# A graph layer with routed experts: routing and a column copy placed elsewhere, unserialised scatter-adds, and a block end without GpSimd's drain

## The edit

Routing on VectorE is split in two: `choose` keeps the first five operations (probabilities and the comparison with the highest), `count` has the other eight. They stood in slot 2 between the scores and the picks of quad i+3; now `choose` ends slot 3 and `count` ends slot 4. `highest` goes from the middle of slot 4 to the end of slot 7. `places` (TensorE) and `settle` (VectorE) go from slot 3 to slot 6 (slot 5 in the last round). ScalarE's column copy `cols_take` of slot 2 is done ahead of `gives`, not behind it. The scatter-adds of one expert's four chunks no longer wait for each other, only for all four of them before the next expert's; empty places get a far index that the bounds check drops, not a spare row. The last chunk of the last expert is done in two halves of 128 columns. Both blocks are opened with `no_gpsimd_drain=True`.

```diff
-        block = ctx.enter_context(nc.Block())
+        block = ctx.enter_context(nc.Block(no_gpsimd_drain=True))
...
     def choose(self, d, n):
...
         own.link(d.tensor_tensor(shown, probs, self.widen(self.best, w), ALU.is_lt))
+
+    def count(self, d, n):
+        lo, hi = self.BATCHES[n]
+        w, own = hi - lo, Own(d, self.own, self.links(n) + 6)
...
         own.link(d.scalar_tensor_tensor(out=shown, in0=shown, scalar=float(EXPERTS), in1=number, op0=ALU.mult, op1=ALU.add))
         own.link(d.tensor_reduce(pick, shown, AX.X, ALU.min))
         own.link(d.tensor_tensor(hot, number, self.widen(self.pick, w), ALU.is_equal))
...
+        def settled(r):
+
+            return 6 if r + 1 < NR else 5
...
-                if k == 3 and r >= 4:
+                if k == settled(r) and r >= 4:
                     route.places(t, r - 4)
...
-                if at == (2, True):
+                if at == (2, "gives"):
                     pairs.cols_take(a, r)
...
+                side_work(r, k, "gives")
                 if real(i + 1):
                     gives(i + 1, k + 1)
                 side_work(r, k, True)
...
-                if at == (2, False) and r >= 4:
+                if at == (3, True) and r >= 4:
                     route.choose(d, r - 4)
+                if at == (4, True) and r >= 4:
+                    route.count(d, r - 4)
+                if at == (7, True) and r >= 3:
+                    d.wait_ge(pairs.logit_done, r - 2 if first else r - 1)
+                    route.highest(d, r - 3)
...
-                    if r + 1 < NR:
-                        d.wait_ge(pairs.logit_done, r - 2)
-                        route.highest(d, r - 3)
-                if k == 3 and r >= 4:
+                if k == settled(r) and r >= 4:
                     route.settle(d, r - 4)
...
+    def pieces(e, c):
+        return ((0, D),) if (e, c) != (EXPERTS - 1, CT - 1) else ((0, D // 2), (D // 2, D))
...
                     g.indirect_dma_start(out_rows, bass.IndirectOffsetOnAxis(ap=target[0:n, h, c:c + 1], axis=0),
-                                         ans[0:n, h, c, :], None, compute_op=ALU.add).then_inc(x.added, 16)
-                    g.wait_ge(x.added, 16 * (CT * e + c + 1))
+                                         ans[0:n, h, c, :], None, bounds_check=REAL_TILES * P - 1, oob_is_err=False,
+                                         compute_op=ALU.add).then_inc(x.added, 16)
+                g.wait_ge(x.added, 16 * CT * (e + 1))
...
-        with nc.Block() as block:
+        with nc.Block(no_gpsimd_drain=True) as block:
```

More of the change, by code:

```diff
@@ L929, in __init__ @@
         self.pos, self.off = b("pos", [P, self.WIDEST]), b("off", [P, self.WIDEST])
-        self.put, self.spare, self.warm = b("put", [P, TILES], i32), b("spare", [P, 1]), b("warm", [P, 1])
+        self.put, self.warm = b("put", [P, TILES], i32), b("warm", [P, 1])
         self.own, self.shifted, self.exped, self.hot_ready, self.place_done, self.put_ready, self.moved = (sem("r_" + name) for name in self.SIGNALS)
@@ L938, in constants @@
         g.iota(self.v["send_all"][:, :, D + 1:DS], [[P, TILES], [0, 1]], base=1, channel_multiplier=1,
-               allow_small_or_imprecise_dtypes=True).then_inc(done, 1)
-        g.iota(self.spare[:, :], [[1, 1]], base=REAL_TILES * P + 1, channel_multiplier=1,
                allow_small_or_imprecise_dtypes=True).then_inc(done, 1)
@@ L967, in choose @@
         w, own = hi - lo, Own(d, self.own, self.links(n) + 1)
-        shown, probs, hot = self.shown[:, 0:w, :], self.probs[:, 0:w, :], self.hot[:, 0:w, :]
-        best, sums, pick, number = self.best[:, 0:w], self.sums[:, 0:w], self.pick[:, 0:w], self.number[:, 0:w, :]
+        shown, probs = self.shown[:, 0:w, :], self.probs[:, 0:w, :]
+        best, sums = self.best[:, 0:w], self.sums[:, 0:w]
         d.wait_ge(self.exped, n + 1)
@@ L976, in choose @@
         own.link(d.tensor_tensor(shown, probs, self.widen(self.best, w), ALU.is_lt))
+    def count(self, d, n):
+        lo, hi = self.BATCHES[n]
+        w, own = hi - lo, Own(d, self.own, self.links(n) + 6)
+        shown, hot, best = self.shown[:, 0:w, :], self.hot[:, 0:w, :], self.best[:, 0:w]
+        pick, number = self.pick[:, 0:w], self.number[:, 0:w, :]
         own.link(d.scalar_tensor_tensor(out=shown, in0=shown, scalar=float(EXPERTS), in1=number, op0=ALU.mult, op1=ALU.add))
@@ L1495, in slot @@
                     pairs.logit(d, r - 2)
-                    d.wait_ge(pairs.logit_done, r - 1)
-                    route.highest(d, r - 3)
                 if real(i - 1):
@@ L1513, in _ @@
                 route.choose(d, NR - 4)
+                route.count(d, NR - 4)
                 for c in range(2):
@@ L1543, in _ @@
                 route.choose(d, NR - 3)
+                route.count(d, NR - 3)
                 route.settle(d, NR - 3, banks[2])
@@ L1952, in _ @@
                     route.choose(d, n)
+                    route.count(d, n)
                     route.settle(d, n)
@@ L2050, in _ @@
                 number_ = rows[:, h, :, D + 1]
-                own.link(d.tensor_scalar(empty[:, h, :], number_, 0.0, route.spare[:, 0:1], ALU.is_equal, ALU.mult))
+                own.link(d.tensor_scalar(empty[:, h, :], number_, 0.0, float(FAR), ALU.is_equal, ALU.mult))
                 own.link(d.scalar_tensor_tensor(out=target[:, h, :], in0=number_, scalar=-1.0, in1=empty[:, h, :],
@@ L2055, in _ @@
                     n = LIVE[c]
[L2056 to L2066, removed]
-                        own.rest(idle)
-                        own.link(d.copy_predicated(one, over[0:n, :], row[0:n, :]))
+                    for k, (lo, hi) in enumerate(pieces(e, c)):
+                        d.wait_ge(x.y_done, CT * e + c + 1 + k)
+                        one, high = ans[0:n, h, c, lo:hi], over[0:n, lo:hi]
+                        d.tensor_tensor(one, banks[4 + (c + k) % 2][0:n, lo:hi], x.b2[0:n, h, lo:hi], ALU.add).then_inc(x.ans_ready, 1)
+                        d.wait_ge(x.ans_ready, CT * e + c + 1 + k)
+                        own.link(d.tensor_scalar(one, one, rows[0:n, h, c, D:D + 1], None, ALU.mult))
+                        own.link(d.tensor_tensor(high, one, one, ALU.not_equal))
+                        own.rest(idle)
+                        own.link(d.copy_predicated(one, high, zero_row[0:n, lo:hi]))
+                        for row, limit, op in ((top_row, BIG, ALU.is_gt), (low_row, -BIG, ALU.is_lt)):
+                            own.link(d.tensor_scalar(high, one, limit, None, op))
+                            own.rest(idle)
+                            own.link(d.copy_predicated(one, high, row[0:n, lo:hi]))
                     d.sem_inc(x.guarded, 1)
@@ L2107, in _ @@
                     n = LIVE[c]
[L2108 to L2114, removed]
+                    for k, (lo, hi) in enumerate(pieces(e, c)):
+                        ready(t, x.ans_ready, CT * e + c + k - 1)
+                        for f in range(FC):
+                            if c == 0:
+                                t.wait_ge(x.m_ready, FC * e + f + 1)
+                            last = nc.tensor.matmul(banks[4 + (c + k) % 2][0:n, lo:hi], mid[:, f, c * P:c * P + n], x.w2[h][:, f, lo:hi],
+                                                    start=(f == 0), stop=(f == FC - 1))
+                        last.then_inc(x.y_done, 1)
                     if c == 1 and e + 1 < EXPERTS:
```

## The computation

```python
xn = _layernorm(x)
q, k, v = x_norm @ Wq.T + bq, x_norm @ Wk.T + bk, x_norm @ Wv.T + bv      # 3125 x 256
dk, dv = silu(edge_attr @ Wdk.T + bdk), silu(edge_attr @ Wdv.T + bdv)     # 53125 x 256
attn = silu(sum(q[dst] * k[src] * dk, axis=1)) * cosine_cutoff(edge_weight)
agg  = segment_sum(v[src] * dv * attn[:, None], dst)
x = x + (xn + agg @ Wo.T + bo) + mix(xn)

h = _layernorm(x)
probs = softmax(h @ gate_w + gate_b)                # 8 experts
idx, prb = argmax(probs), its probability
pos  = running number of the row within its expert - 1;  kept = pos < 489
buf[idx, pos] = h                                   # dropped where not kept
y = relu(buf @ w1 + b1) @ w2 + b2                   # 256 -> 1024 -> 256, per expert
x = x + nan_to_num(y[idx, pos] * prb * kept, nan=0, posinf=1e4, neginf=-1e4)
```

## Where the time went without the edit

| | before |
|---|---|
| time, median of 3 (lowest to highest) | 1292.87 us (1292.28 to 1293.1) |
| the profiled execution: its own time, its span | 1290.83 us, 1288.9 us |
| TensorE busy | 1132.1 us, 88% of the span |
| VectorE busy | 883.0 us, 69% |
| GpSimd busy | 628.3 us, 49% |
| ScalarE busy | 604.8 us, 47% |
| mean granted TensorE clock | 0.947 of full speed |
| chain that ended last | PE 56%, DVE 14%, ACT 6%, issue 4%, DMA 4% |

### One profiled run, no edit

One profiled execution on the slowest core, in us unless ns is written; L12 is line 12 of the kernel. 1 busy time (PEld: TensorE's weight loads), 2 busy tenths in 40 slices (PEclk: granted clock), 3 DMA queues, 4 the chain that ended last, 5 costly groups with the idle time before them and its releaser, 6 DMA issues.

```text
span 1288.9 us, 19286 instructions
## 1 busy us (share of the span) xinstructions
PE 1132.1 (88%) x5726; PEld 702.1 (54%) x5726; DVE 883.0 (69%) x2544; ACT 604.8 (47%) x1480; POOL 628.3 (49%) x593
## 2 busy tenths in 40 slices
PE   5999969999989797979798888989888659999994
PEld 4777735555546364646454555545545437766663
DVE  4877657878787868686868787878777614555443
ACT  2454336656565555565646465646465321212220
POOL 2443476666665657575747475746465102222221
PEclk9999979999999898999989899989899869999998
DMA  9664367777776667585757576757575413345521
GB/s 271 221 231 156 126 189 222 198 205 219 223 220 196 197 193 207 165 225 162 222 160 214 174 211 179 214 167 212 175 201 179 158 38 102 102 106 125 152 40 16
DMA packets 134537, 224.63 MB, mean 174 GB/s; under 512 B 31134, under 2 KB 87140, under 8 KB 134424
## 3 DMA queue, kind: packets, MB, share of 16 engines
q0 software_dynamic: 38960, 114.71, 32.5%
q1 hardware_dynamic: 95464, 108.61, 27.7%
HBM read 191.25 MB, written 33.69 MB: 175 GB/s over the span
## 4 chain that ended last, share of the span: by engine, by line
PE 56%; DVE 14%; ACT 6%; issue 4%; DMA 4%; DVEq 1%; POOL 1%; SPq 0%; POOLq 0%; ACTq 0%
PE bank L1181 9%; PE bank L2103 8%; PE bank L2112 8%; PE bank L731 7%; PE bank L1197 6%; DVE arena L1430 5%; PE bank L740 4%; PE bank L1180 4%; DVE arena L1436 3%; PE bank L1205 3%; PE bank L710 2%; DMA arena<-kv_table,f_idx 2%; ACT f_give L1323 2%; PE bank L1189 1%; DMA f_row<-in_dst_row 1%
## 5 line engine op out<-in xcount | busy, mean ns | idle before, releaser
L1143 POOL DMA_INDIRECT arena<-kv_table,f_idx x416 | 472.1, 1135 | 318.6 <-PE bank L1197 152.2
L1331 ACT ACTIVATE f_dkv<-bank 128x512 f32<-128x512 f32 x416 | 225.0, 593 | 138.7 <-PE bank L1181 138.3
L1430 DVE TENSOR_TENSOR arena<-arena,f_dkv 128x2048 f32<-128x2048 f32 x104 | 237.2, 2281 | 19.2 <-DMA arena<-kv_table,f_idx 16.6
L1181 PE MATMUL bank<-w_side,f_attr 64*128 64x512 f32 x832 | 222.2, 610 | 0.0
L1197 PE MATMUL bank<-arena,f_give 128*64 128x256 f32 x832 | 125.1, 424 | 34.0 <-DVE f_agg_turned L1424 28.9
L1436 DVE CUSTOM_DVE_ANT_0 arena<-bank,arena 128x256 f32<-128x256 f32 x416 | 151.7, 421 | 3.6
L2035 POOL DMA_INDIRECT out_rows<-x_ans,x_target x32 | 51.5, 1609 | 191.0 <-DVEq L2069 98.5
L1323 ACT ACTIVATE f_give<-f_give,f_gate 128x64 f32<-128x64 f32 x416 | 110.0, 344 | 20.6 <-DVE f_gate L1416 20.6
L2112 PE MATMUL bank<-arena,x_mid 128*128 128x256 f32 (+1 forms) x512 | 113.0, 379 | 0.0
L2103 PE MATMUL bank<-x_cols,arena 128*128 128x489 f32 x256 | 107.9, 580 | 0.7 <-ACT x_cols L2076 0.7
L2112 PEld LDWEIGHTS bank<-arena,x_mid 128*128 128x128 f32 (+1 forms) x512 | 94.5, 186 | 18.1 <-issue 3.5
(11 more groups left out here) (232 smaller groups left out, 1722.7 us busy)
## 6 DMA issues: line engine op xcount, KB each, us to landing
f_row<-in_dst_row SPq DMA_DIRECT2D x52, 504.0 KB
arena<-in_e_w SPq DMA_DIRECT2D x16, 1024.0 KB, 7.0
f_attr<-in_attr_pair SPq DMA_DIRECT2D x52, 256.0 KB
arena<-kv_table,f_idx POOLq DMA_INDIRECT x416, 4.4
f_window<-parts_table SPq DMA_DIRECT2D x104, 63.0 KB
kv_table<-n_kv SPq DMA_DIRECT2D x25, 256.0 KB, 2.0
parts_table<-n_parts SPq DMA_DIRECT2D x25, 192.0 KB, 1.9
slots<-n_zeros SPq DMA_DIRECT2D x16, 258.0 KB, 4.1
```

What stands on the lines that cost most here:

```text
L1143: g.indirect_dma_start(kv[:, (place % RING) * QUAD + j, :], None, kv_table, bass.IndirectOffsetOnAxis(ap=idx[:, (place // 2) % RING, (plac ...
L1181: nc.tensor.matmul(out_, attr[part, (n // 2) % 2, at:at + P], w[part, :], start=False, stop=True).then_inc(proj_done, 1)
L1331: a.activation(dkv[:, (n % 2) * QUAD + j, :], banks[PROJ_BANKS[j]][:, :], ACT.Silu).then_inc(silu_done, 1)
L1430: d.tensor_tensor(here, here, dkv[:, (n % 2) * QUAD:(n % 2 + 1) * QUAD, :], ALU.mult).then_inc(mul_done, 1)
```

## Forecast, written ahead of the run

In edge rounds TensorE was taken to bound slots 3 to 7, VectorE slot 7 to slot 2. Terms 40 + 4 - 9 + 1 + 1 = 37 us took 1292.9 to 1256 us, range 1240 to 1277.

## On the chip

New time over old: 0.970, so faster.

The kernel after took 1252.66 us (median of four; 1251.93 to 1255.55) against 1292.57 us for the kernel before on the same chip: a ratio of 0.970 (95% interval 0.968 to 0.972), 39.9 us less. The profiled spans are 1251.3 and 1288.9 us, 37.6 us apart.

The account below looks back on a forecast made before the run.

Parts of the forecast that it names:

- Routing in that place costs 4.4 us a round, about 40 us in all: Edge rounds, slot 2: 67.0 us from choice to choice against 62.6 without; removing routing there saves about 40 us over nine rounds.
- The column copy gives 0.5 us in each of nine rounds, 4 us in all: Slot 2: the earlier ScalarE copy lets TensorE resume about 1 us sooner and helps the clock; 4 us saved.
- The low clock costs 3.1 us a stretch: After TensorE's idle gap in slot 2, the granted clock is 0.73 for 11.5 us, costing about 3.1 us more.
- Highest at slot 7 and settling in slot 6 cost 9 us: Slots 7 and 6: highest costs VectorE 0.4 us a round, settling may delay the gather; together about 9 us lost.
- The tail gives 2 us: Kernel's end: last scatter-add without its 2.95 us wait, less later guards from the halved chunk, net 1 us; shorter barriers 1 us.

## Looking back

### Why the prediction came out right in its sum and wrong in its shares

The sum was forecast as 37 us and measured as 39.9; the time was forecast as 1256 us, with a range of 1240 to 1277, and measured as 1252.66. The direction, the stage and the mechanism (a queue behind the routing in slot 2 starves TensorE, and its clock then falls) hold. The shares do not.

**The main cause.** In slot 2 of each edge round, TensorE waited for ScalarE's column copy, which stood behind the gives, which waited for VectorE's gates, which stood behind 2.6 us of routing. The gap ahead of the transposes was 4.55 us; with the queue cut at both places it is 1.30 us, and the clock behind it stays at full speed in most rounds. A round with routing fell from 66.2 to 62.1 us, about 2.0 us by TensorE's idle time and 2.1 by its busy time, that is, by the clock. The edge rounds gave 32.2 of the 37.6 us between the profiled spans.

**"Routing in that place costs 4.4 us a round, about 40 us in all": too large.** It compared one round without a choice (62.6 us) with one of 67.0. The mean with a choice was 66.2, and the round without one lacked the settling as well (137 VectorE instructions against 155), which goes on being done in its new place. The nearest measure of this term is the kernel after with the choice and the count alone back in slot 2: 21.3 us more, about half of the 40. Undoing all of the routing's moves cost 16.5 us in the time. With only the copy's move undone, so that of the changes to the rounds the routing's moves alone were left, the edge stretch was 850.8 us against 860.4 before: 9.6 us.

**"The column copy gives 0.5 us in each of nine rounds, 4 us in all": this is the step that failed furthest.** With the copy alone put back the kernel took 1274.69 us, 22.0 us more; with all of the routing put back, the copy's move and the tail's changes still gave 1269.19 us against 1291.45 before. In the edge stretch the copy's move alone is worth 16.7 us. Three things were left out. It acts in the rounds without a choice as well (62.6 to 60.5 us for the one from round 3 to 4, and 62.8 again with the copy alone put back). It takes not only its own 0.6 us but the wait for the gives and the gates from TensorE's path; even with the routing gone it shortens the gap from 2.24 to 1.30 us. And it carries the clock: with the gap at 2.24 us the eight rounds showed 0.95 to 0.97, with 1.30 mostly 1.00.

**"The low clock costs 3.1 us a stretch": the right mechanism, somewhat too large, and shared by both moves.** The stretch behind the gap fell from 11.5 us at 0.73 to 8.7 at full clock, 2.8 us, of which 0.4 is the slot numbers' matmuls, moved out of it. Of a whole round the clock is worth less: in the kernel before with matmuls of no use in the gap, a round took 63.96 us at a clock of 1.00 and 65.74 at 0.95. Either move alone left the clock lowered in all of the eight rounds and took 0.3 and 0.1 us a round off TensorE's busy time, where both took 2.1. So the two together are worth 32.2 us in the edge stretch, and 26.3 when each is measured alone. The Trainium skill's page "TensorE: Matmul & The Clock Gate", in "What's actually happening", says that the half-speed state is the default and activity releases it, and that the monitor runs free of the kernel's start. The trace agrees on two levels: the same transposes take 1.11 us at the lower and 0.65 at the full clock. A monitor that runs free would also fit, though no run here shows it to be the reason, that the same gap behind the same work sometimes costs the clock and sometimes not: with the matmuls of no use in the gap, 2.23 us of idle time were followed by transposes of 0.66 us in one round and of 1.11 us in the next.

**"Highest at slot 7 and settling in slot 6 cost 9 us": of the right sign, and smaller.** With choose and count in slot 2 and the other three pieces at their old places or their new ones, the kernel took 1269.19 and 1273.97 us: 4.8 us, and 7.1 in the edge stretch of the profiled executions. Kernels with the same rounds differed by 5.0 us in that stretch, so the size is not known better than that, and it was measured only with the choice still in slot 2.

**"The tail gives 2 us": too small.** From the start of the last scatter-add to the end it was 9.3 us before and 3.0 after. With the drain put back alone it was 8.3, so the drain is 5.3 us, where 1 had been estimated without a row to rest on; the profile showed no instruction in the last 7.8 us, and that blank stretch, which held the last add's landing and then the drain, was the row. The mutual waits and the halved chunk cancelled. Before, the last add started 3.5 us behind the end of VectorE's work on its chunk, and after 1.0 us: 2.5 us gained. But the halved chunk's operations ran from 1241.00 to 1247.27 us, where they had run from 1272.33 to 1276.04 before: 2.6 us longer. With the mutual waits put back alone only 0.1 us was lost in the tail, since the halved chunk gives the adds time and each lands in 2.7 us instead of 3.8; which of these changes freed the last add is not separated by any run.

So it is luck that the sum came out: the errors nearly cancelled. Taken in the order copy, then routing, the edge stretch gave 16.7 and 15.4 us where 4 and 31 (40 less 9) were forecast; with the drain's 4.3 us that is 17 us too little on one side and 16 too much on the other.

### What to carry to other kernels

When an engine waits long, walk the queue behind the wait across all engines, and ask at each link whether the work needs the one ahead of it or merely stands behind it; the cheapest cut can be a 0.6 us copy on a third engine. Two cuts of one queue are not worth the sum of their parts: where TensorE's clock hangs on the gap, as here, both gave 32.2 us and each alone 16.7 and 9.6. Measure each alone and both. A blank at the end of a trace, from the last instruction to the end of the span, is a term of its own and should be priced from the trace like any other.

### What was not expected of the hardware

The clock makes equal rounds of one kernel differ by 1.5 us or more: 61.76 us at 1.00 and 63.34 at 0.97 in the kernel after. Which rounds it hits varied between three kernels with the same rounds, with edge stretches of 828.2, 831.6 and 833.2 us. What decides it round by round beside the gap stays open; a kernel whose gap is closed altogether was not run.

Dropping the rows of empty places makes the scatter-adds small. The DMA view of the last 29 us before, and of the last 22 us after, shows the same 560 packets, 0.50 MB and then 0.01, and their landing:

```profile
q0 software_dynamic: 560, 0.50, 15.0%
...
out_rows<-x_ans,x_target POOLq DMA_INDIRECT x4, 3.8
```

```profile
q0 software_dynamic: 560, 0.01, 1.4%
...
out_rows<-x_ans,x_target POOLq DMA_INDIRECT x4, 2.7
```

By the bytes, almost all places of the last expert are empty, and a dropped row still costs its packet: the add lands in 2.7 us instead of 3.8, which is about the 1.0 us that the tail with the drain put back (8.3 us) has less than the one before (9.3).
